# Three attention stages of a decoder: another order of the stages on four engines

### What does this kernel compute?

```
x = x + attn_a(layernorm(x))            # rope, causal, 16 heads, 4 key heads
x = x + attn_b(layernorm(x), ctx, mask) # queries from x, keys and values from ctx
x = x + ffn_c(layernorm(x))             # gate * (relu(k)^2 @ Wv)
x = x + attn_d(layernorm(x))            # relative positions, biases:
#   content = (q + u) k^T ; pos = relative_shift((q + v) p^T)
#   weights = softmax((content + pos) / sqrt(8)) ; out = (weights @ val) @ Wo + bo
x = x + attn_e(layernorm(x), ctx, ctx)  # as b, with biases, without a mask
x = x + experts_m(layernorm(x))         # 2 of 8 experts per row
```

### What does the change do?

In b, d and e the lists of stages are put in another order, and one wait is added: the residual also waits until this step's weighing is done. GpSimd in d subtracts before it takes the power for the layernorm; VectorE normalises before the residual and the heads; TensorE weighs as the last stage of its step, ahead of the next step's scores; ScalarE in d takes the second exponential earlier.

```diff
@@ GpSimd
-                    stages = ([(diagonal, L["kbd"])] if name == "b" else []) + [(spread, L["kbd"]), (norm_power, L["ln"])] + \
-                             ([(shift, L["s"])] if name == "d" else [])
+                    stages = ([(diagonal, L["kbd"])] if name == "b" else []) + [(spread, L["kbd"])] + \
+                             ([(shift, L["s"])] if name == "d" else []) + [(norm_power, L["ln"])]
@@ ScalarE, d
-                    stages = [(exps_T(0), L["pt"]), (qk_natural, L["qk"]), (v_out, L["v"]), (pos_rows, L["pos"]), (x_out, L["f1"]),
-                              (exps_T(1), L["pt"]), (o_out, L["o"])]
+                    stages = [(exps_T(0), L["pt"]), (qk_natural, L["qk"]), (exps_T(1), L["pt"]), (pos_rows, L["pos"]), (v_out, L["v"]),
+                              (x_out, L["f1"]), (o_out, L["o"])]
@@ VectorE
                 def residual(t, k, q):
                     T = t + u.base
                     dve.wait_ge(s["out"], T + 1)
+                    if u.name in "bde":
+                        dve.wait_ge(s["pv"], begun(u, t + 1, "resid", "pv"))
...
-                    stages = shifts + [(residual, L["resid"]), (heads, L["pv"])] + norm
+                    stages = shifts + norm + [(residual, L["resid"]), (heads, L["pv"])]
@@ TensorE, d
-                    pipeline(pe, [(scores, L["s"]), (prob_xpose(0), L["pt"]), (project, L["qk"]), (values, L["v"]), (weigh, L["pv"]),
-                                  (pos_scores, L["pos"]), (project_out, L["out"]), (xpose, L["f1"]), (prob_xpose(1), L["pt"]),
-                                  (o_xpose, L["o"])], tiles)
+                    pipeline(pe, [(scores, L["s"]), (prob_xpose(0), L["pt"]), (project, L["qk"]), (values, L["v"]), (xpose, L["f1"]),
+                                  (prob_xpose(1), L["pt"]), (pos_scores, L["pos"]), (o_xpose, L["o"]), (project_out, L["out"]),
+                                  (weigh, L["pv"])], tiles)
@@ TensorE, b and e
-                    pipeline(pe, [(scores, L["s"]), (prob_xpose(0), L["pt"]), (project, L["qk"]), (values, L["v"]), (weigh, L["pv"]),
-                                  (project_out, L["out"]), (xpose, L["f1"]), (prob_xpose(1), L["pt"]), (o_xpose, L["o"])], tiles)
+                    pipeline(pe, [(scores, L["s"]), (prob_xpose(0), L["pt"]), (project, L["qk"]), (values, L["v"]), (xpose, L["f1"]),
+                                  (prob_xpose(1), L["pt"]), (o_xpose, L["o"]), (project_out, L["out"]), (weigh, L["pv"])], tiles)
```

### What does the profiler show before the change?

How to read it: one execution, slowest core, us unless ns; L and a number is a source line. 1 busy time by engine, 2 the same in 40 slices (tenths; PEclk the granted TensorE clock), 3 DMA queues, 4 the chain that set the end, 5 groups by cost and what they waited for, 6 DMA issues and landing times. The chain is left out here.

```text
span 2476.3 us, 62906 instructions
## 1 busy us (share of the span) xinstructions
PE 1906.5 (77%) x20877; PEld 1460.3 (59%) x20877; DVE 1433.5 (58%) x3863; ACT 1251.1 (51%) x4126; POOL 1448.8 (59%) x2056
## 2 busy tenths in 40 slices
PE   4888888999976667777777789999800089999991
PEld 3777776888865445555555567777500057666671
DVE  3666665888879654444444568887720035444446
ACT  4777775666658554444444557776511134443440
POOL 7999995454557443333333434343658867777771
PEclk9999999999989797667677889999555589999996
DMA  9300000000000243333333400001001111111117
GB/s 319 73 2 2 2 2 10 17 16 17 16 5 2 86 132 108 103 103 111 103 112 103 130 23 18 19 17 43 1 32 51 51 40 44 44 44 43 44 41 212
DMA packets 114550, 145.15 MB, mean 59 GB/s; under 512 B 14337, under 2 KB 90690, under 8 KB 113474
## 3 DMA queue, kind: packets, MB, share of 16 engines
q1 hardware_dynamic: 105794, 123.56, 16.9%
q0 software_dynamic: 8448, 17.58, 2.1%
HBM read 76.55 MB, written 64.54 MB: 57 GB/s over the span
## 5 line engine op out<-in xcount | busy, mean ns | idle before, releaser
L508 POOL TENSOR_TENSOR veps<-mv,eps 128x1 f32<-128x1 f32 x384 | 73.4, 191 | 682.3 <-DVE mv L926 677.0
L692 ACT ACTIVATE arena<-bank 128x512 f32<-128x512 f32 x384 | 229.6, 598 | 365.2 <-PE bank L1227 364.4
L1227 PE MATMUL bank<-w_sb,arena 128*128 128x128 f32 x1536 | 258.3, 295 | 148.3 <-POOL arena L532 145.6
L1241 PE MATMUL bank<-v,arena 128*64 128x64 f32 x8192 | 334.2, 242 | 1.7 <-ACT arena L692 1.7
L1241 PEld LDWEIGHTS bank<-v,arena 128*64 128x64 f32 x8192 | 296.4, 154 | 40.8 <-issue 21.0
L1227 PEld LDWEIGHTS bank<-w_sb,arena 128*128 128x128 f32 x1536 | 187.2, 150 | 203.9 <-POOL arena L532 174.7
L538 POOL TENSOR_TENSOR root<-ss,half 128x20 f32<-128x20 f32 x64 | 262.4, 4100 | 0.0
L1014 DVE TENSOR_TENSOR x_sb<-x_sb,bank 128x128 f32<-128x128 f32 x256 | 73.2, 286 | 320.4 <-PE bank L1261 297.0
L1081 PE MATMUL bank<-w_sb,xn 128*128 x544 | 257.7, 596 | 0.0
L662 ACT COPY v<-bank 64x64 f32<-64x64 f32 x1024 | 216.1, 211 | 20.0
L579 POOL TENSOR_TENSOR arena<-arena 128x512 f32<-128x512 f32 x136 | 171.1, 1258 | 89.8 <-ACT arena L740 88.8
(11 more groups left out here) (177 smaller groups left out, 4618.7 us busy)
## 6 DMA issues: line engine op xcount, KB each, us to landing
pos_dram<-arena SPq DMA_DIRECT2D x64, 512.0 KB, 2.6
arena<-pos_dram SPq DMA_DIRECT2D x128, 256.0 KB, 3.8
sorted_rows<-arena SPq DMA_DIRECT2D x4, 2244.0 KB, 27.6
arena<-sorted_rows SPq DMA_DIRECT2D x136, 66.0 KB, 1.8
ctx_sb<-in_ctx_in SPq DMA_DIRECT2D x128, 64.0 KB, 1.9
arena<-y_tok SPq DMA_DIRECT2D x32, 256.0 KB, 4.1
w_sb<-in_w SPq DMA_DIRECT2D x3, 2048.0 KB, 13.6
out<-x_sb SPq DMA_DIRECT2D x16, 256.0 KB, 3.4
```

The lines of the kernel that those rows point to most:

```text
L692: act.activation(pT[:, k % 2, half * HALF:(half + 1) * HALF], bank[:, 7, :], ACT.Exp, scale=SCALE).then_inc(s["pT_out"], 1)
L1227: mm = pe.transpose(bank[:, 7, g % (PAIRS // 2) * P:(g % (PAIRS // 2) + 1) * P], probs[:, k % 2, g * P:(g + 1) * P], ident)
L1241: mm = pe.matmul(half_rows(pv_ps, b)[:, g * PVW:g * PVW + PVN], pT[:, k % 2, g * P + b * S:g * P + (b + 1) * S], v2[:, k, b * PVB + g * PV ...
```

### What were the times without the change?

| what | value |
|---|---|
| median time | 2486.4 us |
| the profiled execution's own time, and its span | 2478.52 us, 2476.3 us |
| busy share of the span: PE, DVE, ACT, POOL | 77%, 58%, 51%, 59% |
| residual adds (L1014) of b, d and e in the span | about 400 to 745, 865 to 1435, 1435 to 1745 us |
| d: one step (L1014 starts at 1203.13 and at 1213.37 us) | 10.24 us |
| e: one step (L1014 starts at 1599.93 and at 1604.18 us) | 4.25 us |
| d: scores L1184, start to the start of the add L983 | 0.79 us |
| d: add positions L983; maximum L988; subtract L532 | 1.88; 1.22; 1.90 us |
| d: position scores L1215, start to the start of their copy L668; the copy | 1.26; 1.01 us |
| d: store L390, issue to the issue of the loads L396; issue of both loads | 2.67; 1.08 us |
| e: residual L1014, reciprocal L1005, product L1008 | 0.29, 0.25, 0.29 us |

### What was expected?

The prediction took a ring of waits in d, 10.24 us a step, as the bound. From 2486 us it took 257 for d and 10 for b and e: 2219, so about 2220 us, range 2170 to 2300.

### What happened to the run time?

The changed kernel took 2539.95 us (4 runs, 2531.58 to 2542.07) against 2488.77 us before (4 runs). The ratio is 1.02, with a 95% interval of 1.017 to 1.023: slower by 2%, where 2220 us had been forecast.

The account below looks back on a forecast made before the run.

Parts of the forecast that it names:

- b and e put at a gain of 10 us: In b and e, TensorE already full, fewer changes between small and full matmuls save about 10 us in both.
- the rival: In b and e the residual's wait puts 0.83 us of VectorE work before each step, d unchanged: 2592 us, chance slower 0.02.
- the ring in d: In d, waits through GpSimd's late subtraction, TensorE and VectorE's moments set 10.24 us a step; subtracting first removes 7.6 us waiting.
- The next bound in d, 5.3 to 5.7 us, taken as 6.0 to 6.1: In d, after the cut, shared banks need 5.3 us a step and the DRAM trip 5.7; 6.0 to 6.1 taken.
- the sum: In d, added stage times: shared-bank work 5.3 us a step, and DRAM trip 11.4 us over two steps.
- The saving of 4.15 us a step in d: In d, about 62 full steps each save 4.15 us, 257 us in all.
- The step of 10.24 us: In d before the change, the step length set by a ring of waits: 10.24 us.
- Full clock for TensorE in d: In d, TensorE idles only about 1 us at a stretch and keeps full clock; at 0.69 its work would be 7 us.
- One change fewer between small and full matmuls, 0.1 us a step: In b and e, one such change fewer on TensorE may save 0.1 us a step, about 10 us in both.

### Why was the prediction wrong?

The main cause of the 2%: moving the weighing and the output projection to the end of TensorE's list took away the work that had hidden a wait. TensorE's transpose of the heads waits until ScalarE has copied the transposed x of the same step, as the program has both transposes write one PSUM bank. Before, in e, 1.46 us of weighing and projection stood ahead of the transpose of x (1602.52 to 1603.98 us in the step read), and ScalarE made most of its key, query and value copies meanwhile; after, ScalarE still has them to do (0.91 us of value copies the last) while TensorE stands still, 0.98 us a step in b and 1.16 in e. b went from 4.55 to 5.53 us a step and e from 4.23 to 5.39, the same 0.98 and 1.16: 135 us lost over both, more than the 85 us that d gained. Two runs show the cause. With TensorE's order of before put back alone, b and e took 4.56 and 4.24 us; with only ScalarE's copy moved ahead of the value copies (in d also ahead of the second exponential and the position copy) they took 4.69 and 4.51, and the kernel 2324.8 us, 6.9% under before. No run moved the weighing without the projection.

Point by point:

- **b and e put at a gain of 10 us, as TensorE is full there.** This step failed: they lost 135 us. A full engine only said that no wait was exposed in the old order. The new order has the same work and another set of waits, and the prediction followed only the waits that the diff names (residual, weighing), not those of the stages which moved next to each other. It named a loss in b and e as the rival, but by 0.83 us of VectorE's work behind the residual's new wait, with d unchanged. With VectorE's order of before put back alone, b and e stayed at 5.52 and 5.37 us, and with the residual's wait kept and TensorE's order put back they were at 4.56 and 4.24, so that mechanism did not set the step.
- **GpSimd's place of the subtraction closed the ring in d.** Right. With that move alone in the kernel before, d fell from 9.28 to 5.91 us a step and the kernel took 2266.5 us, ratio 0.908 (0.905 to 0.912).
- **The next bound in d, 5.3 to 5.7 us, taken as 6.0 to 6.1.** It fits the move alone (5.91, with a trip through DRAM of 11.5 us for two steps against the 11.4 of the sum), but it failed for the whole change (7.94). The prediction let the weighing overlap the position copy. In the new order it doesn't: the weighing follows the transpose of the heads, which waits for the value copies and the copy of x, and these stand behind the position copy on ScalarE. At full clock that loop is, from one transpose of the heads to the next, 1221.25 - 1213.59 = 7.66 us: 4.72 from the scores (1215.32) to the end of the position copy (1220.04), for which the sum had 5.1 (5.3 with 0.2 to the next scores), and 2.94 that it left out. With the copy of x moved early the loop is broken, and d took 6.43 us.
- **The saving of 4.15 us a step in d.** Even for the move alone it was too high: 212 us against 257. The step of 10.24 us was taken for all, but the steps were not alike: the mean over 63 was 9.28, and the first 14 adds of d were 7.7 us apart. And part of the 10.24 was low clock and not the ring: one step of the kernel before, from the transpose of the heads at 1115.06 us to the next at 1122.93, in which the granted clock was 1.00 (from 1116 to 1122 us), took 7.87 us, with the wait for the subtraction still in it (2.46 us). The changed kernel's 7.66 us at full clock is hardly shorter. As far as that one step can tell, most of the 85 us that d gained came with the higher clock.
- **Full clock for TensorE in d.** Right for the move alone, where the granted clock was 1.00; in the changed kernel TensorE stood still for 2.3 us at a stretch and not for about 1, and the mean clock was 0.90.
- **One change fewer between small and full matmuls, 0.1 us a step.** No run shows this gain; b and e were never below 4.55 and 4.23 us.

In d VectorE's normalisation also grew from 0.33 to 1.95 us, 1.62 us a step. Its end lies 0.09 us behind that of GpSimd's subtraction, and with VectorE's order of before, where the two don't meet, it is 0.33 us again. In the changed kernel this cost nothing that shows: VectorE still waited 1.9 us ahead of the residual. With the copy of x early, VectorE was busy for 226 of 250 us in d. Whether that, or the later transpose of the heads, makes the 6.43 us there against 5.91 for the move alone was not tried. All in all the other orders, even with the copy mended, are 58 us slower than GpSimd's move alone (2324.8 to 2266.5).

### What carries over to other kernels?

When stages change places in an in-order list, write down for each stage every wait that it has, and ask for each which work stood between it and its releaser, on both engines; a shared bank gives waits between stages that have no data in common. An engine that is 100% busy can lose by a reorder too: here it fell from 200 to 158 us busy of 200. Where the clock is low, ask how much of a step is the clock before pricing a wait. Try the parts of a many-part reorder singly: here one line held a gain of 9%, and the rest turned it into a loss of 2%.

### What did the runs show of the hardware?

VectorE's normalisation of a 128x128 float32 tile took 0.33 us alone, 1.95 us where it started 0.04 us behind GpSimd's subtraction, and 1.07 us where it started 0.91 us behind it; GpSimd's 1.90 us did not change. In the steps shown it ended 0.08 to 0.09 us behind the subtraction. Not every instruction of VectorE is held up so: the residual add, started 0.01 us behind the subtraction, kept its 0.29 us. With GpSimd's move alone in the kernel before:

```profile
1104.32 1.90 POOL L532 TENSOR_TENSOR arena<-arena,mx 128x1024 f32<-128x1024 f32 x1 [1.72 <-DVE mx L988]
1104.33 0.29 DVE L1014 TENSOR_TENSOR x_sb<-x_sb,bank 128x128 f32<-128x128 f32 x1
...
1105.23 1.07 DVE L936 TENSOR_SCALAR xn<-x_sb,mv,rstd 128x128 f32<-128x128 f32 x1
```

The Trainium skill, page "SBUF — State Buffer", section "SBUF: two separate sides", says that VectorE and GpSimd have one pair of ports in common: a GpSimd instruction, or a VectorE instruction that needs the pair (one in a two-port mode, or one with two inputs in SBUF beside a GpSimd instruction that reads SBUF), holds it from start to end, and the other blocks. The trace agrees: the normalisation's end follows the subtraction's at both starting times, and the residual add, with one input in SBUF and one in PSUM, isn't held up. That the normalisation ran in a two-port mode no row shows.

TensorE's granted clock in d was 0.69 on average before, 0.90 in the changed kernel and 1.00 with GpSimd's move alone. It did not follow the busy time: TensorE was busy for 292 of 400 us before and for 277 of 400 in the changed kernel. The longest wait of a step was 2.54 us before and 2.32 in the changed kernel in the steps shown; with GpSimd's move alone no wait of the steps read passed 0.4 us (the longest of its window, 950 to 1200 us, was 1.3). Which property of the step decides is not shown. The weighing of one tile took 1.98 us in the step shown of the kernel with TensorE's order put back, and 1.15 us at the full clock: in d TensorE moved between the two levels, 1.2 and 2.4 GHz. And a low clock lengthens the step itself: in the kernel before the same step took 10.24 us at a mean clock of 0.67 (1200 to 1210 us) and 7.87 where the clock was full.
